# A scan kernel in which the products of tokens 64 to 95 begin one step earlier, in place of an unread product

**Trace summary.** How to read it: one execution, slowest core, us unless ns; L and a number is a source line. 1 busy time by engine, 2 the same in 40 slices (tenths; PEclk the granted TensorE clock), 3 DMA queues, 4 the chain that set the end, 5 groups by cost and what they waited for, 6 DMA issues and landing times.

```text
span 801.4 us, 17323 instructions
## 1 busy us (share of the span) xinstructions
PE 762.5 (95%) x5964; PEld 608.4 (76%) x5964; DVE 570.5 (71%) x2307; ACT 437.3 (55%) x1771; POOL 336.8 (42%) x356
## 2 busy tenths in 40 slices
PE   7799989999999999998999999999999889899998
PEld 5587878788788878887888788878887667655665
DVE  3868888868968995899579987896788467541121
ACT  2655666476835683577456826784366275442321
POOL 1716454535644564344526563455354543330000
PEclk9999998999999999999999999999999999999975
DMA  9810001000000000000000000000000000002012
GB/s 344 280 54 1 22 1 48 27 0 2 20 15 0 2 21 15 1 2 14 21 1 2 14 15 0 2 2 2 1 2 1 1 1 2 1 8 59 22 34 52
DMA packets 17897, 22.33 MB, mean 28 GB/s; under 512 B 4109, under 2 KB 14482, under 8 KB 17170
## 3 DMA queue, kind: packets, MB, share of 16 engines
q1 hardware_dynamic: 16232, 19.78, 8.0%
q10 hardware_dynamic: 1578, 1.45, 0.6%
HBM read 17.82 MB, written 2.10 MB: 25 GB/s over the span
## 4 chain that ended last, share of the span: by engine, by line
PE 71%; DVE 14%; issue 4%; SPq 4%; POOL 3%; ACT 3%; DMA 0%; DVEq 0%; POOLq 0%
PE work_bank L659 20%; PE work_bank L668 16%; PE work_bank L922 7%; PE scores_bank L831 4%; PE scores_bank L707 3%; PE work_bank L651 3%; PE work_bank L742 3%; PE work_bank L629 3%; DVE probsT L1242 2%; DVE probs L1137 2%; DVE xn L1155 2%; ACT probs L1375 2%; SPq L556 2%; SPq L528 1%; PE work_bank L786 1%
## 5 line engine op out<-in xcount | busy, mean ns | idle before, releaser
L1004 POOL TENSOR_TENSOR probs<-probs,rtotal 128x512 f32<-128x512 f32 (+1 forms) x164 | 165.8, 1024 | 209.7 <-DVE rtotal L1231 209.4
L1375 ACT ACTIVATE probs<-probs,nmx 128x128 f32<-128x128 f32 x512 | 198.0, 390 | 72.7 <-DVE nmx L1137 72.4
L1242 DVE COPY probsT<-work_bank 128x512 f32<-128x512 f32 (+1 forms) x164 | 106.6, 665 | 17.3 <-PE work_bank L922 16.8
L668 PE MATMUL work_bank<-L_w,hidden 128*128 128x256 f32 x512 | 113.6, 380 | 0.0
L668 PEld LDWEIGHTS work_bank<-L_w,hidden 128*128 128x128 f32 x512 | 96.1, 190 | 12.8 <-ACT hidden L1427 0.2
L922 PE MATMUL work_bank<-ident,probs 128*128 128x128 f32 x640 | 92.8, 280 | 5.2 <-POOL probs L1004 3.4
L1375 ACT ACTIVATION_READ_ACCUMULATOR probs<-probs,nmx 128x1 f32 x512 | 96.8, 189 | 0.0
L922 PEld LDWEIGHTS work_bank<-ident,probs 128*128 128x128 f32 x640 | 72.7, 142 | 24.3 <-POOL probs L1004 11.3
L1004 POOL TENSOR_TENSOR rstd<-veps,half 128x2 f32<-128x2 f32 (+1 forms) x59 | 40.7, 689 | 115.3 <-DVE veps L1188 115.1
L1137 DVE CUSTOM_DVE_ANT_0 probs<-scores_bank,bias 128x128 f32<-128x128 f32 x256 | 56.9, 284 | 11.0 <-PE scores_bank L707 10.7
L659 PE MATMUL work_bank<-B_actT,L_w 128*128 128x256 f32 (+1 forms) x288 | 60.7, 359 | 1.0 <-DVE B_actT L1205 1.0
(11 more groups left out here) (196 smaller groups left out, 1487.3 us busy)
## 6 DMA issues: line engine op xcount, KB each, us to landing
L_w<-in_L_w SPq DMA_DIRECT2D x4, 1024.0 KB, 14.8
x_all<-in_x SPq DMA_DIRECT2D x8, 256.0 KB, 4.1
cT<-in_ctxT SPq DMA_DIRECT2D x7, 256.0 KB, 2.6
c_in<-in_ctx SPq DMA_DIRECT2D x7, 256.0 KB, 2.7
rows<-in_rows SPq DMA_DIRECT2D x1, 1280.0 KB, 9.7
out<-x_all SPq DMA_DIRECT2D x8, 128.0 KB
bias<-in_mask SPq DMA_DIRECT2D x7, 128.0 KB, 2.1
L_wk<-in_L_wk SPq DMA_DIRECT2D x3, 256.0 KB, 6.5
```

Of the source, the lines that this page charges most:

```text
L668: mm = nc.tensor.matmul(d[:, b * D:b * D + D], xT, w, start=(n == 0), stop=(n == len(todo) - 1))
L1004: return nc.gpsimd.tensor_tensor(out, a0, a1, op)
L1242: nc.vector.tensor_copy(turn_slot(s, i, key)[:, 0:n], d[:, 0:n * P].rearrange("p (j k) -> p j k", j=n))\
L1375: ins = nc.scalar.activation(e_at[slot][:, j, :], src, ACT.Exp, bias=nmx[:, slot, j:j + 1], scale=1.0 if s == "C" else -1.0, accum_out=tot ...
```

**Starting point.**

| what | value |
|---|---|
| time, median of three runs (range) | 802.48 us (801.19 to 804.74) |
| profiled execution: its own time | 803.27 us |
| profiled execution: span of the core | 801.4 us |
| PE busy over the span | 762.5 us (95%) |
| ACT, DVE busy over the span | 437.3 us (55%), 570.5 us (71%) |
| granted clock of PE, 730 to 770 us of the span | 1.00 |
| granted clock of PE, 775 to 801.4 us of the span | 0.50 |
| the products behind the last scan step (tokens 96 to 127) | 795.31 to 797.76 us |

**Computes.**

```python
def step(s, u_t):
    s = jax.nn.silu(s @ A.T) + u_t
    return (s, s)
_, states = jax.lax.scan(step, jnp.zeros((BATCH, 64), U.dtype), U.transpose(1, 0, 2))
ssm_out = jnp.einsum('tbs,sh->bth', states, Cmat)
x = residual + ssm_out
mod = program_probs.mean(axis=1) @ W_prog.T + b_prog
return x + mod[:, None, :]
```

**Modification.**

`SECOND_FROM` is the step from which the products of tokens 64 to 95 may be issued. It is 99 after the change and was 100. Step 99 so takes the first of these products in place of the `occupy`, and PE doesn't wait for the eighth addition there; each of the 16 products moves one step earlier, and step 115 takes an `occupy`, ahead of which PE asks for the eighth addition.

```diff
 CUTS = (0, FIRST, FIRST + SECOND, FIRST + SECOND + THIRD, P)
-FIRST_FROM, SECOND_FROM, THIRD_FROM = 67, 100, 122
+FIRST_FROM, SECOND_FROM, THIRD_FROM = 67, 99, 122
```

**Effect.** Change in run time: -1.4%.

The kernel after takes 791.62 us (median of four runs, 791.26 to 794.21) against 803.61 us for the kernel before in the same comparison (801.19 to 805.11): a ratio of 0.9861 with a 95% interval of 0.9826 to 0.9896. Two later comparisons gave 0.9858 (0.9831 to 0.9885) and 0.9874 (0.9850 to 0.9898). The ratios leave out six executions between 840 and 845 us at a mean clock of 0.91 to 0.92 (three of the kernel before, two with the wait shortened, one with denser products behind the gap), which stay unexplained.

A forecast was written before the change was run, and what follows sets the result against it. The scan's PE, ACT, PE steps set the end. 28 steps at full clock save 10.0 us, wait included, and the products behind some 0.7 us: 802.48 - 10.7 = 791.8 us, range 790.3 to 796.5.

The forecast's parts named there:

- The wait by itself is worth 0.6 us: Scan step 99: removing the unread product's wait for the eighth addition was claimed to be worth 0.62 us alone.
- The gap is the cause of the fall: Step 99: PE's wait of 0.56 us was held to cause the clock's fall; without it, full clock to the end.
- 28 steps at 0.57 us: Scan to step 127: 28 steps at full clock take 15.96 us in place of 25.97, 10.0 us less.
- The work behind the last step: Products behind the last step, 2.45 us at half clock, give back some 0.7 us; additions and stores keep their length.
- No new wait: Step 99: the product issued there needs states DVE formed before the eighth addition, so no new wait was expected.
- The clock falls about 1.3 us behind that gap: Behind step 99, before the change: clock 0.61 in the half microsecond from 771.0, 0.50 from then on.
- The chief doubt: PE idled 1.87 of 10 us at 690 to 700 us at clock 1.00; with another cause, 801.9 us (same: 0.17).

**Why the prediction was right.**

The main cause: the change takes away an idle time of 0.56 us of TensorE at step 99 of the scan, and with it the fall of TensorE's granted clock from 1.00 to 0.50 (2.4 to 1.2 GHz) which had held for the last 30 us of the kernel. The 28 steps from step 99 to step 127 went from 25.97 to 16.12 us. Forecast were 791.8 us; measured were 791.62 us, against 803.61 us before (ratio 0.9861, 0.9826 to 0.9896). The mechanism was right. That the time came out within 0.2 us is in part luck: the forecast gain was 10.7 us, the measured one 12.0 us here and 11.3 and 10.6 us when both kernels ran again (793.69 and 793.55 us after), and 0.86 us of the gain between the two traces lies ahead of step 99, where the kernels are the same.

- **The wait by itself is worth 0.6 us.** Forecast 0.62 us; step 99 went from 1.19 to 0.57 us. When the gap in the kernel before was filled with two more unread products, so that the step stayed at 1.18 us but TensorE worked, the kernel took 794.11 us against 804.84 us on the same chip: nearly the whole gain, with the step as late as before.
- **The gap is the cause of the fall, not the earlier product.** With the old order kept and only the wait shortened from the eighth to the fifth addition the ratio to the kernel before was 0.9862, that of the change. With the new order kept and the wait put back it was 0.9994 (803.88 us). With the gap moved to step 83 the fall moved there too and the kernel took 807.95 us. The prediction had argued this cause from one trace, in which the gap stood just ahead of the fall; these runs show it.
- **28 steps at 0.57 us.** Forecast 15.96 us; measured 16.12 us. The 16 steps with products of tokens 64 to 95 took 9.24 us (768.16 to 777.40), 0.578 us each; those with the products of tokens 96 to 119 take 0.61 us (783.67 to 784.28) and those with an `occupy` 0.55 us (778.50 to 779.05), which nearly cancel.
- **The work behind the last step.** Forecast 0.7 us for the products there, with the additions and stores behind as long as before. The 0.79 us measured from step 127 to the end of the span agree only in sum. The products went from 2.45 to 1.34 us, 1.11 us less, and began 0.11 us sooner behind step 127's matmul, but from their end to the end of the span it took 4.07 us (785.83 to 789.9) in place of 3.64 (797.76 to 801.4), 0.43 us more.
- **No new wait.** The late product at step 99 started 0.21 us behind its scan matmul, with no idle time ahead of it.
- **"The clock falls about 1.3 us behind that gap"** holds for that one execution and isn't a fixed delay: the fall came inside the gap when the wait was put back, 0.3 us behind the gap at step 83, and 3.3 us behind a gap of 0.20 us (the wait put behind the product of step 99, 800.75 us). The Trainium skill, "TensorE: Matmul & The Clock Gate", section "What's actually happening", says that the window over which the chip judges TensorE's activity is free-running and isn't reset when the kernel starts; the spread of these delays agrees with that. The Trainium skill, on the same page in section "HAM oscillation — how this bites in real kernels", gives a length below which idle gaps should not matter; gaps of 0.56 us, and of 0.20 us in six of eight executions, far below it, cost the clock here, so for this scan the measurement decides against that rule.
- **The chief doubt, that a longer idle time ahead of the scan (690 to 700 us) had left the clock at 1.00,** was fair. One answer is that it doesn't hold in every execution: in the trace of the kernel after the clock fell 0.5 us behind the longest gap there (1.25 us; 1.26 us before), but came back within some 3.5 us. The other is that the work around a gap matters. The scan's products are thin: 16 columns of scan and 128 columns of another product in each step. With the wait put back at step 99 and one product of 384 columns more in each of four steps on either side, the same gap of 0.56 us left the clock high in all eight executions (mean clock 0.989 to 0.997, 799.05 us).
- **Why 0.56 us cost 10 us.** The scan doesn't get the clock back. After the gap at step 83 it stayed at 0.50 for 40 us, to the scan's end. With the wait put back at step 99 and products of 384 columns added in steps 108 to 111 it returned, some 8 us behind the first of them, in an execution of 802.94 us: at that price there is next to nothing left to win.

What stays open: why a gap of 0.20 us costs the clock in some executions (six of eight) and not in others, and how dense the work around a gap has to be.

**What to carry to other kernels.**

In a long chain of small dependent steps, look at the granted clock before anything else, and price an idle gap of TensorE by all the steps behind it: 0.56 us cost some 10 us here, about 18 times its length. Ask a semaphore only for what the next instruction needs (the fifth addition in place of the eighth gave the whole gain), or give the engine work it can do while it waits. The busy share doesn't show the loss: from 775 to 780 us TensorE was busy 5.00 of 5.00 us before, at 0.50, and after, at 1.00.

**What was not expected of the hardware.**

Behind the gap of some 1.25 us ahead of the scan the clock stayed at 1.00 in the trace of the kernel before; in that of the kernel after, which has the same instructions there, it fell 0.5 us behind the gap. Timeline of the kernel before, then timeline and windows of the kernel after:

```profile
698.74 0.44 PE L651 MATMUL work_bank<-ident,xn 128*128 128x128 f32 x2 [1.26 <-DVE xn L1155]
```
```profile
696.55 0.44 PE L651 MATMUL work_bank<-ident,xn 128*128 128x128 f32 x2 [1.25 <-DVE xn L1155]
```
```profile
696.00:697.00 1.00, 0.45 (x7) 0.29 (x11) 0.83 (x2) 0.00 (x0) 0.34 (x1) 1.00 0.00 0
697.00:698.00 1.00, 1.00 (x33) 0.83 (x33) 0.75 (x3) 0.00 (x0) 0.00 (x0) 0.53 0.00 0
...
700.00:702.00 2.00, 2.00 (x39) 1.37 (x39) 0.80 (x2) 0.60 (x2) 0.00 (x0) 0.88 0.03 8
```

There it came back by itself within some 3.5 us, among products of 64 to 256 columns without a gap, where the scan kept 0.50 to its end. The clock thus fell behind a gap of 0.20 us in the scan and behind one of 1.25 us ahead of it in some executions and not in others; what differs between the two places is whether the kernel's own work brings it back.

Such dips go with the spread between executions of the kernel after. Of its 16 executions two took 789.39 and 790.74 us at a mean clock of 0.996 to 0.997, five 791.26 to 792.16 us at 0.993, and nine 793.29 to 795.92 us at 0.989: the lower the mean clock, the longer the time, without an overlap. Which gaps cause these dips isn't shown; filling those ahead of the scan didn't change the times measurably (792.37 against 793.55 us).
